# Graph layer kernel: the edge lists are loaded during the order check, and the masks' store is awaited where q's space is first written

**Trace summary.** The page is one execution under the profiler, slowest core; times in us unless marked ns, Lnnn a source line. Parts: engine busy times, 40 slices in busy tenths (PEclk is TensorE's granted clock), DMA queues, the critical chain, the costliest instruction groups (busy, mean ns, idle before and its releaser), DMA issues. The chain is left out here.

```text
span 3212.4 us, 43347 instructions
## 1 busy us (share of the span) xinstructions
PE 2535.0 (79%) x9872; PEld 1870.9 (58%) x9872; DVE 2249.5 (70%) x3512; ACT 833.7 (26%) x1650; POOL 1643.4 (51%) x1559
## 2 busy tenths in 40 slices
PE   1999776664977879996766659788785999689998
PEld 1788443333865657873434347566564767467776
DVE  5766699998866665448999997677465364566665
ACT  0554222222000021012222210001343322155554
POOL 0101577777577741117777757777132353355555
PEclk8999778787999989997787879999887999899999
DMA  2465677776577774437777747777532332251111
GB/s 103 171 205 179 191 210 207 210 209 180 158 217 220 220 236 142 138 115 226 209 211 210 209 124 216 216 225 222 183 118 81 130 118 98 84 183 40 39 39 38
DMA packets 215837, 524.35 MB, mean 163 GB/s; under 512 B 30653, under 2 KB 48425, under 8 KB 215239
## 3 DMA queue, kind: packets, MB, share of 16 engines
q0 software_dynamic: 100160, 328.28, 35.0%
q1 hardware_dynamic: 98182, 161.91, 14.7%
q10 hardware_dynamic: 17280, 31.63, 2.6%
HBM read 439.83 MB, written 81.88 MB: 162 GB/s over the span
## 5 line engine op out<-in xcount | busy, mean ns | idle before, releaser
L1244 POOL DMA_INDIRECT edge_ring<-v_rows,edges_src x626 | 615.5, 983 | 250.7 <-issue 129.8
L1492 PE MATMUL edge_psA<-layer_q_space 128*128 128x256 f32 (+1 forms) x2656 | 635.3, 394 | 118.4 <-DVE layer_q_space L1370 114.8
L1244 POOL DMA_INDIRECT edge_ring<-k_rows,edges_src x626 | 591.9, 945 | 260.4 <-issue 142.4
L1492 PEld LDWEIGHTS edge_psA<-layer_q_space 128*128 128x128 f32 x2656 | 498.3, 193 | 255.1 <-issue 184.9
L1370 DVE TENSOR_TENSOR layer_q_space<-edge_ring,edge_psQ 128x512 f32<-128x512 f32 x664 | 427.8, 688 | 91.6 <-SPq L1213 89.3
L108 PE MATMUL proj_psP<-proj_w,proj_xT 128*128 128x512 f32 x1920 | 466.2, 400 | 7.3 <-DVE proj_xT L846 4.0
L1446 PE MATMUL edge_psQ<-layer_q_space,edge_hotT 128*128 x888 | 339.7, 527 | 101.7 <-DVE edge_ring L1292 72.6
L108 PEld LDWEIGHTS proj_psP<-proj_w,proj_xT 128*128 128x128 f32 x1920 | 359.6, 190 | 92.0 <-DVE proj_xT L846 4.4
L1276 DVE TENSOR_REDUCE layer_scores<-edge_ring 128x32 f32<-128x2048 f32 x166 | 378.1, 2278 | 0.1
L1446 PEld LDWEIGHTS edge_psQ<-layer_q_space,edge_hotT 128*128 128x128 f32 x888 | 211.5, 254 | 200.6 <-issue 161.3
L1292 DVE TENSOR_TENSOR edge_ring<-edge_psQ,edge_ring 128x512 f32<-128x512 f32 x444 | 284.1, 684 | 60.4 <-issue 22.5
(11 more groups left out here) (293 smaller groups left out, 3217.0 us busy)
## 6 DMA issues: line engine op xcount, KB each, us to landing
agg_rows<-layer_q_space ACTq DMA_DIRECT2D x40, 260.0 KB, 3.7
base_rows<-proj_enc SPq DMA_DIRECT2D x40, 256.0 KB, 2.1
k_rows<-proj_out ACTq DMA_DIRECT2D x40, 256.0 KB, 3.6
v_rows<-proj_out ACTq DMA_DIRECT2D x40, 256.0 KB, 2.3
edge_ring<-k_rows,edges_src POOLq DMA_INDIRECT x626, 3.6
edge_ring<-v_rows,edges_src POOLq DMA_INDIRECT x626, 3.7
ffn_downT<-down_rows SPq DMA_DIRECT2D x11, 512.0 KB, 8.8
proj_agg<-agg_rows SPq DMA_DIRECT2D x20, 260.0 KB, 3.0
```

The source lines that it names most:

```text
L1244: pool.indirect_dma_start(ring[:, buffer[n], :], None, rows, bass.IndirectOffsetOnAxis(ap=T["src"][:, t:t + 1], axis=0)).then_inc(landed[b ...
L1492: last = pe.matmul(psA[:, bass.ds(d % 2, 1), e, 0:hi - lo].rearrange("p o w -> p (o w)"), hot[:, s % R, :], wv[:, s % R, lo:hi], start=Fal ...
```

**Timings so far.**

| | before |
|---|---|
| median of the runs | 3223.44 us |
| the profiled execution's own time | 3214.5 us |
| its span | 3212.4 us |
| PE busy | 2535.0 us (79%) |
| DVE busy | 2249.5 us (70%) |
| ACT busy | 833.7 us (26%) |
| POOL busy | 1643.4 us (51%) |
| granted TensorE clock, mean | 0.893 |
| order check, from its first DMA issue to DVE's last instruction | 4.06 to 11.54 us |
| indexing, from its first instruction to DVE's last | 14.52 to 68.52 us |
| masks' store (2016.5 KB): issue, median time to landing | 65.89 us, 7.1 us |

**Reference program.**

```python
xn = _layernorm(x, axis=-1)
for l in range(L):                      # L = 2, on xn
    q = (x @ Wq[l] + bq[l]).reshape(N, H, D)
    k = (x @ Wk[l] + bk[l]).reshape(N, H, D)
    v = (x @ Wv[l] + bv[l]).reshape(N, H, D)
    a = (q[dst] * k[src]).sum(-1) * scale
    amax = jax.ops.segment_max(a, dst, num_segments=N)
    e = jnp.exp(a - amax[dst])
    denom = jax.ops.segment_sum(e, dst, num_segments=N)
    alpha = e / (denom[dst] + 1e-16)
    agg = jax.ops.segment_sum(alpha[:, :, None] * v[src], dst, num_segments=N).reshape(N, C)
    x = agg + (x @ Ws[l] + bs[l]) + enc
```

**Patch.** The six loads of the edge lists move from the indexing stage into the order check's stage, behind the check's own four loads and behind two memsets of `raw`, which GpSimd now does ahead of its other memsets there. Only if `dst` is out of order are they done again in the indexing stage. SyncE waits in the check's stage until they have landed. `raw` now lives through both graph layers, and its room is used again by some small buffers of later stages. The semaphore `masks_out` is made by the layer's own `Memory`, so that the layer now has a semaphore to clear at its end, with a barrier. The indexing stage no longer waits for the masks' store; ScalarE waits for it in `normalise_project`, ahead of its first write to q's space.

```diff
+def load_edges(sp, raw, k, edges, landed):
+
+    full, rest, whole = E // P - (EK - 1) * P, E % P, (EK - 1) * P * P
+    sp.dma_start(raw[:, k, 0:EK - 1, :],
+                 edges[0:whole].rearrange("(k p e) -> p k e", p=P, e=P)).then_inc(landed, 16)
+    sp.dma_start(raw[0:full, k, EK - 1, :],
+                 edges[whole:whole + full * P].rearrange("(p e) -> p e", e=P)).then_inc(landed, 16)
+    sp.dma_start(raw[full:full + 1, k, EK - 1, 0:rest],
+                 edges[E - rest:E].rearrange("(p e) -> p e", p=1)).then_inc(landed, 16)
...
-def order_edges(nc, a, T, ordered):
+def order_edges(nc, a, T, ordered, raw):
...
             @block.gpsimd
             def _(pool):
+                pool.memset(raw[:, 0, :, :], -1).then_inc(blank, 1)
+                pool.memset(raw[:, 1, :, :], 0).then_inc(blank, 1)
                 pool.memset(ones[:], 1.0).then_inc(filled, 1)
                 pool.memset(count[:], 0.0).then_inc(filled, 1)
...
+                sp.wait_ge(blank, 2)
+                for k, name in enumerate(("dst", "src")):
+                    load_edges(sp, raw, k, a[name], raw_in)
+                sp.wait_ge(raw_in, 96)
...
-def index_edges(nc, a, T, ordered, names):
+def index_edges(nc, a, T, ordered, names, raw, masks_out):
...
-                pool.memset(raw[:, 0, :, :], -1).then_inc(filled, 1)
-                pool.memset(raw[:, 1, :, :], 0).then_inc(filled, 1)
...
-                sp.wait_ge(filled, 2)
...
                 disorder = sp.value_load(T["disorder"][0:1, 0:1], min_val=0, max_val=E)
                 with sp.If(disorder > 0):
                     for k in range(2):
-                        load(k, ordered[k].rearrange("e o -> (e o)"))
+                        load_edges(sp, raw, k, ordered[k].rearrange("e o -> (e o)"), landed)
                 with sp.Else():
-                    for k, name in enumerate(("dst", "src")):
-                        load(k, a[name])
+                    sp.sem_inc(landed, 96)
...
                 sp.wait_ge(w_in, 16 * 4 * KC)
-                sp.wait_ge(masks_out, 16)
...
@@ normalise_project: rest, sums and down_scale lie in raw's room @@
                     act.copy(w[:, 0, i, :], T["w_rows"][:, i, :]).then_inc(w_highs, 1)
                     if i == KC - 1:
                         high(0)
+                act.wait_ge(masks_out, 16)
+
                 def q_part(i):
...
@@ edge_attention: ends, back, best and ones lie in raw's room @@
...
                     m = Memory(nc, stack, f"layer{layer}")
+                    if not layer:
+                        masks_out = m.sem("masks_out")
```

More of the change, by code:

```diff
@@ L210, in order_edges @@
         total = m.ps("total", [P, 1])
-        landed, filled, steps, counted, summed = (m.sem(s) for s in ("landed", "filled", "steps", "counted", "summed"))
+        landed, filled, steps, counted, summed, blank, raw_in = (
+            m.sem(s) for s in ("landed", "filled", "steps", "counted", "summed", "blank", "raw_in"))
         with nc.Block() as block:
@@ L339, in _ @@
                     turns(vec, ET, turn)
-def index_edges(nc, a, T, ordered, names):
+def index_edges(nc, a, T, ordered, names, raw, masks_out):
     with ExitStack() as stack:
         m = Memory(nc, stack, "index")
-        raw = m.sb("raw", [P, 2, EK, P], I32)
         rows = m.sb("rows", [P, 2, EK, P])
@@ L379, in index_edges @@
         w_in = m.sem("w_in")
-        masked, masks_out = m.sem("masked"), m.sem("masks_out")
+        masked = m.sem("masked")
         ends = m.sb("ends", [P, 2, CH])
@@ L394, in index_edges @@
         blocks = [(b, min(P, SLOTS - b * P)) for b in range(-(-SLOTS // P))]
-        landed, filled, built, step_done, counted, summed, picked, placed, spread_done, turned, ends_done, ends_sum \
-            = (m.sem(x) for x in ("landed", "filled", "built", "steps", "counted", "summed", "picked", "placed",
+        landed, built, step_done, counted, summed, picked, placed, spread_done, turned, ends_done, ends_sum \
+            = (m.sem(x) for x in ("landed", "built", "steps", "counted", "summed", "picked", "placed",
                                   "spread", "turned", "ends", "ends_sum"))
         copied, begun_done, stepped = m.sem("copied"), m.sem("begun"), m.sem("stepped")
-        full = E // P - (EK - 1) * P
-        rest = E % P
         flip_groups = [(g, min(4, G - g)) for g in range(0, G, 4)]
@@ L602, in _, with normalise_project @@
                           stop=True).then_inc(ends_sum, 1)
-def normalise_project(nc, a, T, xn_dram, k_dram, v_dram, base_dram, ternary, names):
+def normalise_project(nc, a, T, xn_dram, k_dram, v_dram, base_dram, ternary, names, masks_out, space):
     with ExitStack() as stack:
@@ L637, in normalise_project @@
         mag = m.sb("mag", [P, RAW, KC, P], F32R)
-        rest = m.sb("rest", [P, KC, P], F32R)
-        sums = m.sb("sums", [P, UNITS, KC])
+        space = space[:].rearrange("p k b e -> p (k b e)")
+        rest = space[:, 0:C].bitcast(F32R).rearrange("p (c e) -> p c e", e=P)
+        sums = space[:, C:C + UNITS * KC].bitcast(F32).rearrange("p (u c) -> p u c", c=KC)
+        down_scale = space[:, C + UNITS * KC:C + (UNITS + FK) * KC].bitcast(F32).rearrange("p (f c) -> p f c", c=KC)
         half = m.sb("half", [P, 8, KC])
-        down_scale = m.sb("down_scale", [P, FK, KC])
         psW = [m.ps(f"psW{i}", [P, KC, P]) for i in range(2)]
@@ L696, in store_unit @@
                         sp.wait_ge(rests, f + 1)
-                        sp.dma_start(ternary["rows"][2][at, C:2 * C].rearrange("p (c e) -> p c e", e=P), rest[:].bitcast(F32)
+                        sp.dma_start(ternary["rows"][2][at, C:2 * C].rearrange("p (c e) -> p c e", e=P), rest.bitcast(F32)
                                      ).then_inc(rest_out, 16)
@@ L876, in low_unit @@
                             vec.wait_ge(rest_out, f * 16)
-                        vec.tensor_tensor(rest[:], psW[u % 2][:], mag[:, u % RAW].bitcast(F32), ALU.subtract
+                        vec.tensor_tensor(rest, psW[u % 2][:], mag[:, u % RAW].bitcast(F32), ALU.subtract
                                           ).then_inc(rests, 1)
@@ L1152, in edge_attention @@
         masks_in = m.sem("masks_in")
-        ends = m.sb("ends", [P, 2, CH])
-        best = m.sb("best", [H, 2 * CH])
-        back = m.sb("back", [P, 2, CH])
+        ends, back = (T["space"][:, k * 2 * CH:(k + 1) * 2 * CH].rearrange("p (e c) -> p e c", e=2) for k in range(2))
+        best = T["space"][0:H, 4 * CH:6 * CH]
         shared = m.sb("shared", [P, 2])
@@ L1165, in edge_attention @@
         hotT = [hotT_rows[:, k, :] for k in range(2)]
-        ones = m.sb("ones", [1, P], BF16)
+        ones = T["space"][0:1, 6 * CH:6 * CH + P // 2].bitcast(BF16)
         built = m.sem("built")
@@ L1268, in _ @@
             def _(vec):
-                vec.memset(ones[:], 1.0).then_inc(built, 1)
+                vec.memset(ones, 1.0).then_inc(built, 1)
                 vec.memset(scores[:, USED * H:], 0.0).then_inc(padded, 1)
@@ L1322, in _ @@
                 c.wait()
-                vec.tensor_reduce(best[:], pair, AX.X, ALU.max).then_inc(best_done, 1)
+                vec.tensor_reduce(best, pair, AX.X, ALU.max).then_inc(best_done, 1)
                 vec.wait_ge(best_out, 1)
-                c.then(vec.tensor_tensor(back[:], psb.rearrange("p (e c) -> p e c", e=2),
+                c.then(vec.tensor_tensor(back, psb.rearrange("p (e c) -> p e c", e=2),
                                          T["chunk_of"][:].unsqueeze(1).to_broadcast([P, 2, CH]), ALU.mult))
                 c.wait()
-                c.then(vec.tensor_reduce(shared[:], back[:], AX.X, ALU.add))
+                c.then(vec.tensor_reduce(shared[:], back, AX.X, ALU.add))
                 c.wait()
@@ L1430, in spread_row @@
                         pe.wait_ge(distant, j - 1)
-                    pe.matmul(psB[j % 2], ones[:], rows_at[k % 2][0:1, at * P:at * P + B * P], start=True, stop=True
+                    pe.matmul(psB[j % 2], ones, rows_at[k % 2][0:1, at * P:at * P + B * P], start=True, stop=True
                               ).then_inc(spread, 1)
@@ L1466, in _ @@
                 pe.wait_ge(ends_done, 1)
-                pe.matmul(pse, T["head_of"][:], ends[:].rearrange("p e c -> p (e c)"), start=True,
+                pe.matmul(pse, T["head_of"][:], ends.rearrange("p e c -> p (e c)"), start=True,
                           stop=True).then_inc(ends_in, 1)
                 pe.wait_ge(best_done, 1)
-                pe.matmul(psb, T["of_head"][:], best[:], start=True, stop=True).then_inc(best_out, 1)
+                pe.matmul(psb, T["of_head"][:], best, start=True, stop=True).then_inc(best_out, 1)
                 for n, (g, k) in enumerate(parts):
@@ L2485, in gps_layer @@
         with ExitStack() as edges:
-            share_edges(nc, Memory(nc, edges, "edges"), T)
+            edge_space = Memory(nc, edges, "edges")
+            share_edges(nc, edge_space, T)
```

(10 more changed lines are left out.)

**Outcome.** About level: a run takes 0.19% less time than it did.

The changed kernel took 3218.68 us (median of 16 runs, 3212.93 to 3222.91), beside 3223.41 us for the kernel before (16 runs, 3217.45 to 3232.3). The ratio is 0.9981, with a 95% interval of 0.9973 to 0.999: 3.2 to 8.7 us faster, 6.1 us by the ratio and 4.7 by the medians. The profiled execution took 3217.84 us, its span is 3216.1 us. That of the kernel before was a lucky one (3214.5 us, 9 us under its median), so the two spans can't be compared, only the stages in front.

A forecast was written before the change was run, and what follows sets the result against it. The prediction held that DVE's chain sets the stage ends where both parts act, while every other engine waits. Gains of 4.3 and 4.0 us, less 0.5 and 0.7, gave 7.1 of 3223.4: 3216.2 us, range 3211 to 3222.

The forecast's parts named there:

- The early loads: Start of the indexing: DVE starts on the edges at about 15.5 us instead of 19.83, 4.3 us gained.
- The reserve for a longer check: Order check's stage: SyncE's new wait for the edges may run a little past DVE's cast; 0.5 us taken off.
- The masks' store: End of the indexing: without the wait x is issued at about 70 us and lands at about 73, 4 us earlier.
- ScalarE's new wait: In `normalise_project`: the wait for the masks' store comes long after the store has landed; no cost counted.
- The barrier at the first layer's end: End of the first graph layer: one further barrier, estimated to cost 0.7 us.
- The sum: Whole kernel: 4.3 - 0.5 + 4.0 - 0.7 = 7.1 us gained, of 3223.4.
- a gain of more than 0.2%: Whole kernel: faster by over 0.2%, a time under 3217.0 us; chance 0.55.
- the case that had 0.41: Whole kernel: a time within 0.2% of the kernel before; chance 0.41.
- The loss by a shifted clock: Long matmul stages: shifted start meets TensorE's clock otherwise, losing say 10 us, for 3226 us; slower by over 0.2%: chance 0.04.

**Why the prediction was right, and in which terms it was off.**

The measured median, 3218.68 us, lies in the range of 3211 to 3222 us, 2.5 us above the predicted 3216.2.

**The cause of the measured gain.** Two stretches in which every engine waited for a DMA became shorter. The load of the edges fell out between the order check and the indexing: VectorE started the indexing at 15.18 us in place of 19.83, because the edges had landed by the end of the check, which came no later for it. The store of the masks no longer held up the next stage: from VectorE's last instruction of the indexing to its first of the projection 8.53 us became 5.17. Together the first projection matmul came at 80.50 us in place of 87.95. With the early loads alone the kernel took 4.3 us less than the kernel before (ratio 0.9986, 0.9975 to 0.9997), with the moved wait alone 3.6 us less (0.9989, 0.998 to 0.9997), and with neither move, but with all of the new placement of `raw` and of the buffers in its room, the same within the noise (0.9997, 0.9988 to 1.0006).

**The early loads (4.3 us forecast, less 0.5 for a longer check).** The forecast had VectorE start on the edges at about 15.5 us, held up only by SyncE's read of the disorder count. That is what the trace shows, at 15.18 us, 4.65 us earlier than before. The reserve for a longer check was not needed in this trace: the cast that ends the check ended at 11.39 us in place of 11.54. Over more traces it looks less needless. VectorE's wait for the check's own loads of `dst` took 6.06, 6.14, 6.44, 6.57 and 6.79 us in the five traces of kernels that issue the edges' loads behind them (mean 6.40), and 5.83, 6.01 and 6.20 us in the three of kernels that don't (mean 6.01). Eight traces do not settle whether these 0.4 us are chance. What was lost instead was 0.55 us within the indexing stage, which took 49.24 us from VectorE's first to its last instruction in place of 48.69; over the four executions read for it (before, changed, either part alone) it took 48.5 to 49.2 us. What was left at the end of the stage was 4.1 us, against 3.8 forecast.

**The masks' store (4.0 us forecast, 3.4 measured).** This is the term that was mis-sized most. The forecast put x's issue 1.5 us after VectorE's end, from a stretch with two stage ends and some memsets; it was 1.05 us. But it held that x would land some 3 us after its issue, so that the store's last bytes cost it only 0.4 us. It took 4.12 us where it had taken 2.60, since x was now issued 3.7 us after the store, while that still moved at 492 and 484 GB/s. The start of the stage moved by 4.9 us against the work, and 1.5 of them went back into x's way. The same was seen with the moved wait alone: issue 1.06 us after VectorE's end, landing 4.48 us later. In all five traces in which x was issued behind the moving store (two of the changed kernel, one with the moved wait alone, two with VectorE's count of the edges done twice or three times), it was usable 7.8 to 8.2 us after the store's issue, whether it was itself issued 3.3 or 3.7 us behind it.

**ScalarE's new wait** was forecast to cost nothing, and did. The store's bytes had moved by about 67 us, where the rate fell from 484 to 128 GB/s. ScalarE reaches the wait only behind its casts of the weights, at 83.3 us, and writes the first q tile at 94.25 us:

```profile
76.96 6.34 ACT L806 CAST proj_w<-layer_q_space 128x512 fp32r<-128x512 f32 x12
...
93.33 0.69 DVE L911 TENSOR_TENSOR proj_qsum<-proj_psP,proj_bias 128x512 f32<-128x512 f32 x1 [1.21 <-PE proj_psP L108]
...
94.25 0.62 ACT L813 CAST layer_q_space<-proj_qsum 128x512 fp32r<-128x512 f32 x1
```

**The barrier at the first layer's end (0.7 us forecast, 0.37 measured).** From the layer's last store to the next stage's first load it is 4.35 us in place of 3.98, and 4.34 to 4.36 us in the six other traces with the barrier. The 0.7 was an estimate for which the forecast named no row.

**The sum.** Forecast 7.1 us; by the trace 7.45 - 0.37 = 7.1. That the two agree to a tenth is in part luck: 0.6 too much for the store was made up by 0.3 too little for the loads and 0.3 too much for the barrier, and in a second execution of the changed kernel the first projection matmul came at 81.34 us, which makes the sum 6.2. The medians of 16 and 16 runs gave 4.7 us and the ratio 6.1, with an interval from 3.2 to 8.7. A second comparison of the same two kernels gave 6.5 us by the medians, 9.3 by the ratio and 5.2 to 13.9 by the interval. The gain of 7.1 us lies in both. The 2.4 us that the first medians miss are therefore not shown to be a loss: single runs of the kernel before went from 3217.45 to 3232.3 us in the first comparison, and the stretch from the first projection matmul to the end took 3135.6 and 3139.5 us in the two profiled executions of the changed kernel, against 3124.4 in that of the kernel before, with most of the difference in the stages that gather by edge. None of the three is typical: the first and third lie 0.8 and 9 us under their kernel's median, the second 7 us over it. The forecast held a gain of more than 0.2% for the likeliest case, with a chance of 0.55, and placed the time only 0.8 us beyond that bound. It did not come out: the gain was 0.15% by the medians and 0.19% by the ratio, which is the case that had 0.41.

**The clock.** The loss by a shifted clock that was named as the way to the other side is not seen. The granted clock of the changed kernel's 16 runs went from 0.886 to 0.898, and runs of 0.887 and 0.898 were its fastest (3212.93 us) and its slowest (3222.91 us). Where the clock did differ, the changed kernel had the better of it: from 85 to 95 us it was granted at 0.56 in the trace of the kernel before and at 1.00 in both of the changed kernel, and the stretch from the first projection matmul to the first gather of k took 253.1 us before and 251.9 and 252.2 after. That the shift brought the clock is not shown: from 60 to 75 us it was 0.50 in one execution of the changed kernel and 1.00 in the other.

**What stays open.** With the changed kernel and VectorE's count of the edges done twice, the first matmul came 5.4 us later than in the kernel before, and the time was 4.8 us longer (1.3 to 8.7), as it should be. With the count done three times it came 16.5 us later, and the time was only 7.4 to 15.8 us longer over 7 runs, where 16.8 was to be expected. Whether that is chance or the later stages take up a larger shift was not settled.

**What to carry to other kernels.**

At a barrier between two stages, ask which engine ends last: where it is a DMA whose data is needed much later, or could have been asked for earlier, moving the wait or the load takes that tail out of the front of the program, here 4.65 and 3.4 us. Count the gain at the first instruction behind the next stage's loads and not at the barrier, because a store that still moves can hold up the loads issued behind it, here by 1.5 us, with both issued by SyncE. To gain more here, the store would have to be issued earlier, or x ahead of it; no run tried either. A gain of 0.2% is better read from the front of the trace, where two executions of one kernel agree within a microsecond, than from a few runs whose rest scatters by ten.

**What the runs showed of the hardware that was not expected.**

- A transfer's tail is not only its bytes. The masks' store of the kernel before moved its last bytes between 71 and 72 us, at 161 GB/s, and nothing moved in the next window:

```profile
72.00:73.00 1.00, 0.00 (x0) 0.00 (x0) 0.00 (x0) 0.00 (x0) 0.00 (x0) 0.50 0.00 0
```

Yet the next stage, which waited for the store, issued its first load only at 74.45 us. With 1.05 us for the end of a stage, as in the changed kernel, the store landed at about 73.4 us by this estimate, 1.4 to 2.4 us after its last byte. (The trace's own figure of 7.1 us from issue to landing would say 73.0 us. With the placement alone the same figure is 10.4 us, which lies behind the first load of the stage that waited for the store, so it is not relied on.) The Trainium skill, page "DMA: Bandwidth & Descriptors", section "Anatomy of one DMA", puts a fixed cost of about 2.0 us on each DMA that GpSimd issues, most of it the receipt of the last write. This store was issued by SyncE, and its 1.4 to 2.4 us from last byte to landing are of that size.
- In the five traces with x issued behind the moving masks' store, x was usable 7.8 to 8.2 us after the store's issue, though its own issue lay 3.3 us behind the store's in two of them and 3.7 us in three: issued earlier, it did not land earlier.
- The second execution of the same changed kernel ran everything from the check to x's issue 0.73 us later: the check's first VectorE instruction waited 6.79 us for the first loads of `dst` in place of 6.06, as this row of its timeline shows:

```profile
10.13 0.49 DVE L249 TENSOR_TENSOR disorder_down<-disorder_here,disorder_after 125x320 f32<-125x320 int32 x1 [6.79 <-DMA disorder_after<-dst]
```

So the wait for the first DMAs of this program varies by as much as a small term of a forecast, from 5.83 to 6.79 us over eight traces.
